# VectorE's order within a group of an edge attention, rearranged

**Profiler page.** One profiled execution on the slowest core, in us unless ns is written; L12 is line 12 of the kernel. 1 busy time (PEld: TensorE's weight loads), 2 busy tenths in 40 slices (PEclk: granted clock), 3 DMA queues, 4 the chain that ended last, 5 costly groups with the idle time before them and its releaser, 6 DMA issues. The chain is left out here.

```text
span 5714.0 us, 68837 instructions
## 1 busy us (share of the span) xinstructions
PE 4282.7 (75%) x19341; PEld 3363.4 (59%) x19341; DVE 3824.1 (67%) x8689; ACT 1620.3 (28%) x3857; POOL 3378.5 (59%) x3109
## 2 busy tenths in 40 slices
PE   4566666467777678886986888789788878878886
PEld 4445544354444556665885666578566657756664
DVE  6644444355554569997436999753599985679997
ACT  3333333220000332222443222234322223422221
POOL 2488888517777367773136777403677750067774
PEclk9788888679999889998998999899899989989988
DMA  4488888716667578777027777612678762067776
GB/s 155 100 121 123 124 121 123 151 45 207 209 207 192 154 241 240 241 235 171 22 72 224 240 236 238 170 37 76 203 238 242 238 170 70 15 218 233 235 229 151
DMA packets 508435, 959.75 MB, mean 168 GB/s; under 512 B 85846, under 2 KB 298020, under 8 KB 507251
## 3 DMA queue, kind: packets, MB, share of 16 engines
q0 software_dynamic: 224512, 549.90, 40.3%
q1 hardware_dynamic: 283426, 404.92, 22.0%
q10 hardware_dynamic: 128, 0.52, 0.0%
HBM read 718.56 MB, written 236.50 MB: 167 GB/s over the span
## 5 line engine op out<-in xcount | busy, mean ns | idle before, releaser
L1445 POOL DMA_INDIRECT L2a_rows<-kv_rows,typed_index x960 | 965.1, 1005 | 292.5 <-issue 292.5
L1750 PE MATMUL L2a_sums<-L2a_weighted,L2a_hot 128*128 128x264 f32 x2784 | 794.7, 431 | 226.5 <-DVE L2a_weighted L1600 188.3
L865 POOL DMA_INDIRECT sum_rows<-L0s_rows,L0s_row_of x464 | 733.3, 1580 | 153.8 <-issue 119.5
L1750 PEld LDWEIGHTS L2a_sums<-L2a_weighted,L2a_hot 128*128 128x128 f32 x2784 | 556.7, 210 | 372.3 <-DVE L2a_weighted L1600 212.7
L1739 PE MATMUL L2a_query<-x,L2a_turned 128*128 x2784 | 719.7, 405 | 49.5 <-ACT L2a_turned L1694 26.1
L1739 PEld LDWEIGHTS L2a_query<-x,L2a_turned 128*128 128x128 f32 x2784 | 562.6, 205 | 149.3 <-issue 55.8
L1270 POOL DMA_INDIRECT L1s_rows<-rows,index x464 | 456.5, 984 | 303.2 <-ACTq L87 161.9
L1445 POOL DMA_INDIRECT L3a_rows<-feature_rows,index x464 | 485.5, 1046 | 154.4 <-issue 154.4
L2274 POOL TENSOR_SCALAR L2d_here<-hold,mask 128x256 f32<-128x256 f32 x200 | 187.1, 953 | 597.7 <-DVE hold L2350 300.5
L1445 POOL DMA_INDIRECT hold<-kv_rows,typed_index x432 | 434.4, 1006 | 172.5 <-issue 172.5
L1000 PE MATMUL L0s_message<-features,L0s_share 128*128 x928 | 312.9, 496 | 294.2 <-ACT L0s_share L965 294.2
(11 more groups left out here) (415 smaller groups left out, 8449.4 us busy)
## 6 DMA issues: line engine op xcount, KB each, us to landing
code_rows<-L1s_code SPq DMA_DIRECT2D x116, 512.0 KB
L3a_code<-code_rows SPq DMA_DIRECT2D x116, 512.0 KB, 3.7
L0s_wide<-source_rows SPq DMA_DIRECT2D x116, 256.0 KB, 4.0
L2a_turn<-turned_rows SPq DMA_DIRECT2D x87, 256.0 KB, 4.4
L2a_pens<-mask_rows SPq DMA_DIRECT2D x87, 256.0 KB
L2a_hot<-hot_rows SPq DMA_DIRECT2D x87, 256.0 KB, 4.0
kv_rows<-L2d_key_rows SPq DMA_DIRECT2D x50, 384.0 KB, 2.6
kv_rows<-L2d_value_rows SPq DMA_DIRECT2D x150, 128.0 KB, 2.4
```

Of the source, the lines that this page charges most:

```text
L865: pool.indirect_dma_start(c.sum_rows[u], bass.IndirectOffsetOnAxis(ap=row_of[:, 4 * n + u:4 * n + u + 1], axis=0), rows[n % ring][:, u, :] ...
L1445: pool.indirect_dma_start(rows[n % ring][:, u, :], None, table, bass.IndirectOffsetOnAxis(ap=index_of[:, t:t + 1], axis=0)).then_inc(lande ...
L1750: last = pe.matmul(sums[(m * WP + j) % held][:, :], hot[quad % 2][:, j % 2 * 2 + k, :], weighted[:, 2 * j + k, :], start=k == 0, stop=k == 1)
```

**Old kernel.**

| | before |
|---|---|
| time, median of 3 | 5704.68 us |
| the profiled execution, its own time | 5715.67 us |
| its span | 5714.0 us |
| TensorE matmul busy | 4282.7 us (75%) |
| VectorE busy | 3824.1 us (67%) |
| GpSimd busy | 3378.5 us (59%) |
| ScalarE busy | 1620.3 us (28%) |
| mean granted clock of TensorE | 0.893 |

**Task.**

```python
# layer 2, once per l of 3 (H = 8 heads, HD = 32)
q_dst = Q[dst]
kt = _typed_transform(K[src], W_E[l], edge_type)
scores = jnp.sum(q_dst * kt, axis=-1) / scale
scores = scores * mu[l].T[edge_type]
m = jax.ops.segment_max(scores, dst, num_segments=N)
e = jnp.exp(scores - m[dst])
s = jax.ops.segment_sum(e, dst, num_segments=N)
w = e / (s[dst] + 1e-10)
agg = jax.ops.segment_sum(V[src] * w[..., None], dst, num_segments=N)
# layer 3
alpha = alpha + jnp.sum(enc * h_dst, axis=-1)
alpha = jnp.where(alpha >= 0, alpha, 0.2 * alpha)
# ... the same softmax and weighted sum of h_src
```

**Patch.** Only the order of VectorE's program within a group changes; no operation is added or taken away, and the programs of the other engines stay. `reduce(n, 1)` follows its product directly, ahead of the chain's first step. Adds 5, 6 and 7 of the group before last move one or more places up. `product(n, 2)` and `reduce(n, 2)` move up around `grow`, ahead of `pick_own`, and `product(n, 3)` moves up ahead of `weigh(m, 0)`. `reduce(n, 3)` stands between the first and the second add of m instead of behind the second.

```diff
                 if more:
                     join(n, 0)
                     product(n, 1)
+                    reduce(n, 1)
+                if tail:
+                    add(m - 1, 5, before[5])
                 if chain:
                     chain_up(m)
                 if tail:
-                    add(m - 1, 5, before[5])
+                    add(m - 1, 6, before[6])
                 if chain:
                     chain_down(m)
                 if more:
-                    reduce(n, 1)
+                    join(n, 1)
+                    product(n, 2)
                 if chain:
                     grow(m)
+                if more:
+                    reduce(n, 2)
                 if tail:
-                    add(m - 1, 6, before[6])
+                    add(m - 1, 7, before[7])
                 if chain:
                     pick_own(m)
-                if more:
-                    join(n, 1)
-                if chain:
                     join_own(m)
                     reach_first(m)
                     reach_last(m)
                     spread_fall(m)
                     lower(m)
                 if more:
-                    product(n, 2)
-                if tail:
-                    add(m - 1, 7, before[7])
+                    product(n, 3)
                 if chain:
                     weigh(m, 0)
                     rescale(m, now[0])
                 if more:
-                    reduce(n, 2)
+                    join(n, 2)
                 if chain:
                     weigh(m, 1)
                     add(m, 0, now[0])
                 if more:
-                    product(n, 3)
-                    join(n, 2)
+                    reduce(n, 3)
                 if chain:
                     weigh(m, 2)
                     add(m, 1, now[1])
                 if more:
-                    reduce(n, 3)
                     join(n, 3)
                 if chain:
                     weigh(m, 3)
```

**After the run.** The edit cost 2.0% of the run time.

The changed kernel takes 5826.11 us, the median of 8 runs (5816.3 to 5830.31), against 5706.62 us for the kernel before beside it. The ratio is 1.0205, 95% interval 1.0194 to 1.0217: 119 us slower. The profiled execution has a span of 5819.0 us, 105.0 us above that of before; that is less than 119 because the profiled execution of before took 5715.67 us, 9 us above its median.

The account below looks back on a forecast made before the run. The prediction took the VectorE-TensorE loop (21.6 us slow, 19.9 us fast) against the gathers' 21.0 us as the bound. 116 groups at 0.35 us, 41 us, plus 8 us at stage ends made about +48 us: 5752 us, range 5702 to 5805.

Parts of the forecast that it names:

- the gathers set the pace before, 21.0 us a group: Attention stages: 16 GpSimd gathers, each 1.005 us plus 0.305 us of issue, make about 21.0 us per group.
- the first half of the ring: VectorE from scan_up to the end of weigh(m, 0): 10.2 us without waits, predicted to become about 12.5 us.
- TensorE's part: From the end of weigh(m, 0) to flatten: four totals and two asks, 9.1 us, or 7.4 us at high clock.
- groups with a slow start: Groups where TensorE takes 9.1 us after weigh(m, 0); loop through both engines predicted at 21.6 us, above the gathers' 21.0.
- fast ones: Groups where TensorE's clock stays high and it takes 7.4 us; loop predicted at 19.9 us, below the gathers' 21.0.
- 0.35 us on a group: Estimated growth per attention group if most groups are slow; over 116 groups, 41 us.
- the mixture of before: Share of slow and fast groups in the kernel before; most taken as slow, from a granted clock of 0.93.
- the slow case: TensorE taking 9.1 us from the end of weigh(m, 0) to flatten, for a loop of 21.6 us.
- 8 us come on at the ends of the stages: Weighing ends later behind the last gathered rows, some 2.6 us in each of three L2a stages, 8 us more.

**Why the direction was right and the size was not.**

The forecast was 5752 us, with a range of 5702 to 5805. The kernel takes 5826.11 us, 119 us more than before instead of 48.

**The main cause.** In each group, VectorE and TensorE form a ring: scan_up, the chain of small steps, weigh(m, 0), then TensorE's four totals and two asks, flatten, and the next scan_up. The change moved two of VectorE's big operations from behind weigh(m, 0) to ahead of it, and by lengthening TensorE's waits it also made the ring's TensorE part run longer at the low clock. The ring went from 20.3 us with 0.9 us of slack, waits for gathered rows included, to 22.3 us with none (12.67 us to the end of weigh(m, 0), 9.57 us to the end of flatten), while with the gathers setting the pace a group had taken 21.2 us. With just those two operations moved in the kernel before, it took 5805.66 us; with them put back in the changed kernel, 5725.09 us; with TensorE kept busy by extra matmuls in its waits and VectorE's order as changed, 5741.26 us.

**That the gathers set the pace before, 21.0 us a group: right.** 24 middle groups of each L2a stage take 21.00 us on average; the three slower last ones, whose rows land late, bring the mean to 21.2. Raising TensorE's granted clock from 0.94 to 1.00 in the unchanged order, by eight extra matmuls per group, left the time at 5713.29 us, ratio 1.0008 (0.9999 to 1.0018), with VectorE waiting for rows 198.8 us. The Trainium skill, page "Perfetto Trace Analysis", section "Identifying the Most-Contended Engine", says to find the bottleneck by the highest occupancy and to optimize that engine first. Here the trace disagrees: VectorE was the busiest, 364.56 of 400 us, but GpSimd, with 308.01, set the pace, since 0.3 us of issue that isn't counted as busy follows each of its gathers.

**That the first half of the ring grows to 12.5 us: right.** It was worked out from 10.2 us without waits and two moved operations of 1.15 us; it measures 12.67 us. Behind the sum lies a detail that the forecast didn't have: of the operations, the one between lower and weigh(m, 0) costs nothing, because a round trip through TensorE and ScalarE lasts 2.39 us there in any case. Moving product(n, 3) back alone left 5814.89 us. The price is paid by what stands ahead of lower, or, with the two operations moved alone, by what doesn't fit into the round trip (4.91 us from lower to the end of weigh(m, 0) instead of 2.39).

**That TensorE's part stays as it was: wrong, and this is the step that failed.** The forecast took 9.1 us for groups with a slow start and 7.4 us for fast ones, in the mixture of before, and put 0.35 us on a group. But the mixture was not given; the change made it. TensorE's weight loads for unflatten (the step behind lower) waited 78.6 us for lower before and 189.6 us after. Before, 14 to 17 of the 25 middle groups of an L2a stage had low clock (1.2 GHz) between weigh(m, 0) and flatten; after, all 25 had it, and low clock lasted 5.2 us per group instead of 2.7. The part took 9.57 us on average, more than the slow case assumed, and the L2a group grew by 1.0 us (22.28 - 21.24), or by 1.3 us without the late last groups, not by 0.35. That all groups would be slow wasn't the whole miss: by the forecast's own numbers it comes to 0.6 us (12.5 + 9.1 - 21.0) in 116 groups, 70 us.

That low clock and not the waiting itself makes the part long is shown by ten extra matmuls per group in those waits: 7.97 us, low clock 1.4 us, and 85 of the 119 us back. The 85 us don't undo the loss place by place: 47.7 of the 87.9 us of the L2a stages came back and 25.4 in L3a, which had lost 17.4. In L2a the gathers' own instructions were 34.5 us longer than before and VectorE waited for rows again (135.3 us), so there the clock no longer was what was left to gain. The Trainium skill, "TensorE: Matmul & The Clock Gate", section "What's actually happening", says that the throttled state is the default and that activity releases it; by that rule, the traces agree: filling the waits alone took the granted clock between 3200 and 3600 us from 0.88 to 0.98.

**That 8 us come on at the ends of the stages: wrong.** The stages from first to last scan_up grew by 105.3 us, the spans by 105.0; nothing is left for the ends. From the last scan_up to the last addition a stage took 17.5 to 18.8 us before and 17.6 to 18.6 after.

**Not settled.** The kernel with both operations put back is still 0.24% (0.14 to 0.33) above before, and the changed one with extra matmuls 0.58%. In the first, the three L2a stages from first to last scan_up are together 2.8 us longer than before and L3a 2.8 us; another 5.3 us of its profiled execution lie ahead of the first attention stage, where the order wasn't changed. Low clock per L2a group is 3.9 us in it, not 2.7, and 0.32 us of slack is left instead of 0.93; what of this makes the rest was not tried apart. In L3a, moving the two operations alone cost 1.0 us, while the whole change cost 17.4. With product(n, 3) alone put back L3a stayed 18.4 us above before, with both put back 2.8 us, so the loss there hangs on reduce(n, 2) standing ahead of lower; which of the other moves it needs for that was not tried. And why gathers become longer in some orders stays open.

**What to carry to other kernels.**

Before operations are moved into an engine's waits, follow the ring that joins this engine with the next: here one product was free where a round trip leaves a hole whatever is done (11 us of 119 came back without it), and an operation ahead of it cost its full length (about 1.1 us a group for a reduce). Then ask what the other engine does in the meantime, for a TensorE that is made to wait longer may come back at half its clock and lengthen its own half of the ring. And where a wait shows up behind the change (119.4 us at the additions here), look whether it is the cause or only where the faster side meets the slower one.

**What the runs showed of the hardware.**

- TensorE's clock can be the dearer half of a wait. Ten matmuls of no use per group, 232.0 us of them busy in the L2a stages, made the changed kernel 85 us faster.
- A new order can uncover other time. Between add(m, 2) and product(n, 0), VectorE's program loads block numbers into registers; before the change, waits put down to issue at that product came to 8.9 us in L2a, after it to 65.9 us, 81 times and up to 0.8. In one group of the changed kernel add(m, 2) waits 1.18 us and the product behind it 0.81 us; in the next, add(m, 2) doesn't wait and the product waits 0.81 us all the same. What uncovers the loads was not tried. They didn't set the end there, as scan_up started 0.04 us after flatten anyway.
- A gather's instruction takes 0.95 us on its own and up to 2.0 us beside a weighing of VectorE. In the middle L2a groups of the kernel before, all 73 gathers above 1.1 us overlap one (those that overlap take 1.06 us on average, the others 0.96); with reduce(n, 2) and product(n, 3) moved alone, all 222 do (1.29 and 0.95). Many that overlap aren't longer, and what decides it was not tried.
